# An edge pass that opens with the query rows of its first tiles, the zero fill of the aggregate rows moved to the feed-forward ahead of it

## The chip, the cores and the metric

The kernel runs on one core of a Trainium2 chip. The metric is the device time of one execution in microseconds (us). Five engines work beside each other: TensorE (PE in the profile, its weight loads PEld), VectorE (DVE), ScalarE (ACT), GpSimd (POOL) and SyncE (SP), which here only issues transfers (its queue is SPq in rows). They meet by semaphores.

## The reference, cut to what matters

A graph of 3125 nodes with 256 features and 53125 edges, sorted by destination, goes through four layers, each with a residual: a gated graph network of five steps, a mixture of six experts, an attention over edges, and a switch layer of eight experts. The change bears on the second and the third:

```python
x = x + _L0_ffn_ref(_layernorm(x)[None], ...)[0]         # six experts, the two best of a token
x = x + _L1_gnn_ref(_layernorm(x), ..., src, dst)        # attention over the edges
...
q_att = jnp.einsum('nhd,rhde->rnhe', q, relation_att)
v_msg = jnp.einsum('nhd,rhde->rnhe', v, relation_msg)
attn_score = jnp.sum(q_att[etype, col_idx] * k[row_idx], axis=-1)
score = attn_score * (relation_pri[etype] / SQRT_DK)
m = jax.ops.segment_max(score, col_idx, num_segments=n)
ex = jnp.exp(score - m[col_idx])
denom = jax.ops.segment_sum(ex, col_idx, num_segments=n)
alpha = ex / denom[col_idx]
agg = jax.ops.segment_sum(alpha[..., None] * v_msg[etype, row_idx], col_idx, num_segments=n)
out = _typed_matmul(agg.reshape(n, 256), a_linears, node_type)
```

Here `row_idx` is the source and `col_idx` the destination of an edge, with 4 heads of 64, 8 relations and 4 node types.

## The kernel before, in words

The order of the work is written out by hand: each phase is a block with one program for each engine, with barriers between phases.

**The feed-forward** (`phase_ffn0`) ends in `phase_experts`. TensorE, ScalarE and VectorE loop over five groups of 625 tokens and six experts, with all weights in on-chip memory. Beside them GpSimd and SyncE prepare the attention: GpSimd makes small constants (`nothing` is a row of zeros in each partition, line 1082), SyncE fills `node_dram` (line 1093) and the 3584 rows of `xs_dram` (line 1094) from them, and GpSimd, after waiting for both (line 1084), scatters the node numbers with 25 indirect transfers (line 1086).

**The tables** (`phase_tables`) give each node a query row in `q_dram` and eight rows of keys and values, one for each relation, in `kv_dram`, scattered by GpSimd. The kernel barrier after them is at line 1261.

**The edge pass** (`phase_attend`). The edges are 416 tiles of 128. Four tiles are a *unit*, eight units (u from 0 to 7) an iteration, and there are 13 iterations; the first is written out as "first", then comes a loop, "final" and "tail". For each unit:

- GpSimd gathers four times 128 rows of `kv_dram` (`c_rows`, line 1530). There are buffers for eight units. From iteration 1 on it first waits until the message product of the unit that held the buffer is done (`msg_done`, line 1526).
- SyncE loads four windows of 128 query rows (`c_q_win`, line 1554), eight of which can be held; from the ninth on it waits for TensorE. Since edges are sorted, the 128 destinations of a tile lie in a window from `s.base`, which is read into registers for two units at once (line 78). For every fourth unit it also loads the destination keys of a batch of 16 tiles (`c_key`, line 1547, four transfers).
- VectorE makes the selection of the next unit (`c_sel`, line 1635), a 0/1 matrix of edge by row of the window; TensorE turns it (line 1732), ScalarE copies it back (`c_selT`, line 1571), and TensorE spreads the query rows to the edges (line 1742).
- VectorE multiplies them with the gathered keys (`c_prod`, line 1654) and sums for each head (`c_score`, line 1658).
- After four units the batch of 16 tiles is softmaxed: shifts and scans on VectorE in the step of unit 4 (lines 1670 to 1680), the exponent on ScalarE (line 1598), sums in the step of unit 5 (lines 1687, 1690), shares in that of unit 6 (lines 1697, 1699).
- Six units behind (`BEHIND = 6`), VectorE weighs the gathered values (`c_msg`, line 1646), TensorE sums them by destination (line 1754), and ScalarE writes them to `aggT` (line 1588).

A step of VectorE in the first iteration is: selection of unit u + 1, the batch's part if there is one, the message product of unit u - 6 if there is one, the product of unit u.

`aggT` (in on-chip memory, 128 partitions of 2 x 3264) has to be zero before ScalarE writes to it from unit 6 on. `agg_dram` takes what windows cut off at their borders: its first 3200 rows have to be zero before `phase_borders` scatters to them (line 1894) and `phase_project` reads them (lines 1944, 1945). Before the change the one is zeroed by VectorE (line 1722), and the other is filled from its zeros by SyncE (line 1558), as the first thing on its queue.

Of the kernel before, what the change touches and what calls it, by code (L numbers as in the profile page):

```python
# [17 lines left out]
F32 = mybir.dt.float32  # L18
# [3 lines left out]
N, D, E = 3125, 256, 53125  # L22
TP, NT, GT = 125, 25, 5
P = 128
FH = D // P
ET = -(-E // P)
EC = -(-ET // P)
NPAD = 3200
# [1019 lines left out]
def phase_experts(nc, s, xT, gate, weights):  # L1048
# [4 lines left out]
    with ExitStack() as ctx:  # L1053
# [24 lines left out]
        @block.gpsimd  # L1078
        def _(pool):
            pool.iota(ids[:, :], pattern=[[TP, NT]], base=0, channel_multiplier=1).then_inc(drawn, 1)  # L1080
            pool.memset(away[:, :], NOWHERE).then_inc(drawn, 1)
            pool.memset(nothing[:, :], 0.0).then_inc(drawn, 1)
            pool.wait_ge(drawn, 3)
            pool.wait_ge(filled, 16 * 2)
            for n in range(NT):
                pool.indirect_dma_start(out=s.node_dram, out_offset=bass.IndirectOffsetOnAxis(ap=s.slot[:, n:n + 1], axis=0), in_=ids[:, n:n + 1],
                                        in_offset=None).then_inc(named, 16)
            pool.wait_ge(named, 16 * NT)

        @block.sync  # L1090
        def _(sp):
            sp.wait_ge(drawn, 3)
            sp.dma_start(s.node_dram.rearrange("(p k) o -> p (k o)", p=P), away[:, :]).then_inc(filled, 16)
            sp.dma_start(s.xs_dram.rearrange("(p k) n -> p k n", p=P), nothing[:, :].unsqueeze(1).to_broadcast([P, SORTED, D])).then_inc(filled, 16)

        @block.tensor
# [375 lines left out]
def phase_attend(nc, s, q_dram, kv_dram, agg_dram, aggT, edge_cols, stat):  # L1472

    with ExitStack() as ctx:
        def sb(name, shape, dt=F32):
# [10 lines left out]
        share = sb("share", [P, BT * HEADS])  # L1486
        names = ("up", "zeroed", "idx_ready", "sel_ready", "turned", "selT_ready", "q_done", "prod_done", "red_done", "score_t", "s_step",
                 "ex_done", "alpha_t", "alpha_ready", "msg_done", "agg_done", "win_done", "w_step", "stat_step", "share_done")
        (up, zeroed, idx_ready, sel_ready, turned, selT_ready, q_done, prod_done, red_done, score_t, s_step,
         ex_done, alpha_t, alpha_ready, msg_done, agg_done, win_done, w_step, stat_step, share_done) = (s.sem("c_" + n) for n in names)  # L1490
# [48 lines left out]
        @block.sync  # L1539
        def _(sp):  # L1540
            def windows(j, u, part):
                if u % 4 == 0:
                    k = u // 4

                    wait(sp, s_step, j * (2 * S_STEPS) + (S_STEPS * (k - 2) + 5))
                    for h in range(HEADS):
                        sp.dma_start(key[h * BT:(h + 1) * BT, k, :], s.dst_dram[bass.ds(j * (2 * BT) + k * BT, BT), :]).then_inc(key_in[k], 16)
                if u % 2 == 0:
                    regs[0] = load_columns(nc, SP, s.base, j * (QUADS * 4) + u * 4, 8, N - 1)
                for k in range(4):  # L1550
                    slot = (u * 4 + k) % 8
                    if k % 2 == 0:
                        wait(sp, q_done, j * (QUADS * 2) + (u * 2 + k // 2 - 3))
                    sp.dma_start(q_win[:, slot, :], q_dram[bass.ds(regs[0][slot], P), :]).then_inc(q_in[slot], 16)

            regs = [None]
            sp.wait_ge(up, 3)
            sp.dma_start(agg_dram[0:NPAD].rearrange("(p t) n -> p t n", p=P), aggT[:, 0, 0:D].unsqueeze(1).to_broadcast([P, NT, D])).then_inc(zeroed, 16)
            for u in range(QUADS):
                windows(0, u, "first")  # L1560
            with sp.Fori(1, ITERS) as j:
                for u in range(QUADS):
                    windows(j, u, "inner")
            sp.wait_ge(zeroed, 16)

        @block.scalar
        def _(act):
# [37 lines left out]
            def step(j, u, part):  # L1605
# [7 lines left out]
                if has_messages(u, part):  # L1613
                    if part == "first" and u == BEHIND:
                        act.wait_ge(zeroed, 16)
                    if u % 2 == 0:
# [15 lines left out]
        def _(dve):  # L1632
# [68 lines left out]
            def step(j, u, part):  # L1701
# [14 lines left out]
                if part != "tail":  # L1716
                    multiply(j, u)

            dve.memset(same[:, 0:1], 0.0).then_inc(up, 1)
            dve.memset(same[:, P:P + 1], 0.0).then_inc(up, 1)  # L1720
            select(0, 0)
            dve.memset(aggT[:, :, :], 0.0).then_inc(up, 1)
            dve.wait_ge(up, 3)
            every_step(dve, step)
# [273 lines left out]
def phase_attention(nc, s, a):  # L1998

    q_dram = nc.dram_tensor("q_dram", [QROWS, D], F32, kind="Internal").ap()  # L2000
    kv_dram = nc.dram_tensor("kv_dram", [N * RELS, 2 * D], F32, kind="Internal").ap()
    agg_dram = nc.dram_tensor("agg_dram", [DUMP + 2 * ET, D], F32, kind="Internal").ap()
    stat_dram = nc.dram_tensor("stat_dram", [HEADS, BT * EB * 4], F32, kind="Internal").ap()
# [398 lines left out]
def build(nc, a, out, stop="0123"):  # L2402
    with ExitStack() as ctx:
# [4 lines left out]
        s.node_dram = nc.dram_tensor("node_dram", [SORTED * P, 1], I32, kind="Internal").ap()  # L2408
        s.xs_dram = nc.dram_tensor("xs_dram", [SORTED * P, D], F32, kind="Internal").ap()
        s.dst_dram = nc.dram_tensor("dst_dram", [ET, P], F32, kind="Internal").ap()  # L2410
        s.ends_dram = nc.dram_tensor("ends_dram", [2 * (ET + 1)], F32, kind="Internal").ap()
# [56 lines left out]
```

## Time and profile before

| | us |
|---|---|
| median of 3 runs | 4476.8 |
| lowest and highest run | 4473.59 and 4476.99 |
| the profiled execution, its own time | 4469.06 |
| its span | 4467.3 |
| mean granted clock of TensorE | 0.934 |
| busy: TensorE | 3809.3 (85%) |
| busy: VectorE | 1491.5 (33%) |
| busy: GpSimd | 1057.5 (24%) |
| busy: ScalarE | 856.8 (19%) |

The profile is of one execution; its times are microseconds from the span's start. The shares are means over phases that are limited by different engines, so a change in one phase is read in the rows of that phase.
### The profile page before, as it was taken

The page shows a single profiled execution, that of the slowest core. Times are in us where ns is not written, and L with a number is a line of the kernel's source. Part 1 is how long each engine was busy: PE and PEld are TensorE (multiplying, and loading weights), DVE is VectorE, ACT ScalarE, POOL GpSimd, SP SyncE. Part 2 cuts the span into 40 slices and gives each one's busy share as a digit, 9 for nine tenths or more (in the row PEclk, how much of TensorE's full clock was granted, in tenths as well). Part 3 has the DMA queues.
Part 4 walks back from the last instruction along what each step waited for, and adds up shares of the span by engine and source line. Part 5 has one row for each costly group of instructions (what it writes and reads, how often), then busy time and mean ns, then how long its engine had stood idle before and what let it go on. Part 6 is the DMA issues. An engine that isn't in the chain of part 4 may idle for free. (4 is left out here: it accounts for less than half of the span.)

```text
span 4467.3 us, 43732 instructions
## 1 busy us (share of the span) xinstructions
PE 3809.3 (85%) x13451; PEld 2278.4 (51%) x13451; DVE 1491.5 (33%) x3448; ACT 856.8 (19%) x2436; POOL 1057.5 (24%) x1026
## 2 busy tenths in 40 slices
PE   6678989999999999999999699959958888665793
PEld 3444544545455545555555377744436767533462
DVE  6762011011101010111011533344458898845004
ACT  2100011000101100111000233313324444302221
POOL 4777730000000000000000020022257777401103
PEclk9888999999999999999999799979979999876896
DMA  7784232332132323322332110025578888513222
GB/s 240 258 300 156 82 64 94 103 103 96 66 106 94 103 83 104 102 93 73 116 111 80 60 34 0 0 75 237 243 252 281 281 286 281 173 37 98 84 94 77
DMA packets 377706, 582.86 MB, mean 130 GB/s; under 512 B 78177, under 2 KB 327331, under 8 KB 374322
## 3 DMA queue, kind: packets, MB, share of 16 engines
q1 hardware_dynamic: 262854, 354.26, 23.8%
q0 software_dynamic: 62688, 174.03, 11.6%
q10 hardware_dynamic: 52033, 52.89, 3.9%
q8 instruction: 76, 1.25, 0.1%
q14 instruction: 55, 0.45, 0.0%
HBM read 457.27 MB, written 131.93 MB: 132 GB/s over the span
## 5 line engine op out<-in xcount | busy, mean ns | idle before, releaser
L785 PE MATMUL bank<-a_ring,hr 128*128 128x448 f32 (+1 forms) x2100 | 815.8, 550 | 77.6 <-DMA a_ring<-a_dram 74.7
L785 PEld LDWEIGHTS bank<-a_ring,hr 128*128 128x128 f32 (+1 forms) x2100 | 403.7, 194 | 483.5 <-issue 469.5
L699 DVE SCALAR_TENSOR_TENSOR g_scratch<-bank,b_hh,g_scratch 128x448 f32<-128x448 f32 x70 | 47.9, 684 | 1614.0 <-PE bank L810 1614.0
L785 PE MATMUL bank<-a_ring,x 128*128 128x448 f32 (+1 forms) x1400 | 533.8, 542 | 2.9 <-ACT x L492 2.9
L1530 POOL DMA_INDIRECT c_rows<-kv_dram,c_idx x416 | 451.7, 1086 | 153.2 <-issue 126.2
L423 POOL DMA_INDIRECT a_dram<-wt,addr x416 | 409.6, 985 | 190.7 <-issue 117.5
L1171 POOL MEMSET k_ones<- 125x125 f32 x1 | 0.2, 204 | 1898.1 <-ACTq L1157 1898.1
L785 PEld LDWEIGHTS bank<-a_ring,x 128*128 128x128 f32 (+1 forms) x1400 | 265.0, 190 | 267.4 <-issue 263.5
L810 PE MATMUL bank<-hT,w_hh 128*128 128x448 f32 x840 | 350.6, 540 | 2.9 <-DVE g_scratch L703 2.9
L1754 PE MATMUL bank<-c_sel,c_msg 128*128 128x128 f32 x1664 | 228.3, 294 | 62.9 <-DVE c_msg L1646 60.8
L1754 PEld LDWEIGHTS bank<-c_sel,c_msg 128*128 128x128 f32 x1664 | 208.5, 204 | 87.0 <-issue 52.3
L1742 PE MATMUL bank<-c_q_win,c_selT 128*128 128x256 f32 x832 | 204.5, 389 | 31.8 <-DMA c_q_win<-q_dram 27.8
L810 PEld LDWEIGHTS bank<-hT,w_hh 128*128 128x128 f32 x840 | 156.0, 190 | 144.8 <-issue 139.1
L815 PE MATMUL bank<-x,w_in 128*128 128x448 f32 x504 | 210.0, 539 | 0.0
L1588 ACT COPY aggT<-bank 128x254 f32 x416 | 154.9, 372 | 155.7 <-PE bank L1754 143.7
L1742 PEld LDWEIGHTS bank<-c_q_win,c_selT 128*128 128x128 f32 x832 | 153.9, 196 | 53.0 <-issue 28.3
L1133 ACT ACTIVATE eh<-bank,eb 128x313 f32<-128x313 f32 x240 | 125.3, 522 | 263.1 <-PE bank L1110 263.1
L1151 DVE SCALAR_TENSOR_TENSOR x<-bank,gate_now,x 125x256 f32 x150 | 72.5, 483 | 250.8 <-PE bank L1120 237.8
L1654 DVE TENSOR_TENSOR c_prod<-c_rows,bank 128x512 f32<-128x512 f32 x208 | 133.4, 680 | 61.9 <-DMA c_rows<-kv_dram,c_idx 35.4
L481 ACT ACTIVATE g_scratch<-bank,b_sum 128x448 f32<-128x448 f32 x140 | 88.8, 634 | 325.0 <-PE bank L815 313.7
L1110 PE MATMUL bank<-xT,ew 128*128 x480 | 132.7, 432 | 20.9 <-ACTq L1127 20.9
L815 PEld LDWEIGHTS bank<-x,w_in 128*128 128x128 f32 x504 | 95.8, 190 | 93.7 <-issue 93.7
(374 smaller groups left out, 4618.6 us busy)
## 6 DMA issues: line engine op xcount, KB each, us to landing
a_ring<-a_dram SPq DMA_DIRECT2D x140, 1120.0 KB
c_q_win<-q_dram SPq DMA_DIRECT2D x416, 128.0 KB
a_dram<-zero_row SPq DMA_DIRECT2D x7, 5600.0 KB, 19.6
a_ring<-a_dram ACTq DMA_DIRECT2D x35, 1120.0 KB
said<-kw_dram SPq DMA_DIRECT2D x37, 512.0 KB, 5.5
x_w<-in_L_ffn_w_dram SPq DMA_DIRECT2D x16, 1024.0 KB
g_scratch<-kw_dram SPq DMA_DIRECT2D x19, 512.0 KB, 5.1
a_virt<-a_dram ACTq DMA_DIRECT2D x7, 1300.0 KB
```

Source lines behind the costliest of these rows:

```text
L423: pool.indirect_dma_start(out=s.a_flat, out_offset=bass.IndirectOffsetOnAxis(ap=addr[:, i:i + 1], axis=0), in_=wt[:, i:i + 1], in_offset=N ...
L481: act.activation(gate[:, g, :], gate_bank[g % 3][:, 0:CH], ACT.Sigmoid, bias=b_sum[:, g:g + 1]).then_inc(gate_act, 1)
L785: mm = pe.matmul(agg_bank[n % 2][f][:, 0:CH], hr[l % 2][0:m, t, f * P:(f + 1) * P], ring[0:m, (n * KGS + g) % AG, t % KG, :], start=(t == ...
L810: mm = pe.matmul(gate_bank[g % 3][:, 0:CH], w_hh[:, f, part * P:(part + 1) * P], hT[:, f, now], start=(f == 0), stop=(stop and f == FH - 1))
L815: mm = pe.matmul(gate_bank[g % 3][:, 0:CH], w_in[:, l, f, part * P:(part + 1) * P], agg_of(l, c, f), start=(start and f == 0), stop=(f == ...
L1110: i = pe.matmul(s.bank[nh % HB][:, 0:n], w[layer][:, e, f, m * P:(m + 1) * P], rhs, start=(f == 0), stop=(f == FH - 1))
L1133: act.activation(to, s.bank[n % HB][:, 0:size], ACT.Relu, bias=b[layer][:, e * FH + m:e * FH + m + 1]).then_inc(ev, 1)
L1530: pool.indirect_dma_start(out=rows[:, u, k, :], out_offset=None, in_=kv_dram, in_offset=bass.IndirectOffsetOnAxis(ap=idx[:, u * 4 + k:u * ...
L1588: act.copy(aggT[:, :, bass.ds(base[i % 8] + 1, P - 1)], bank[:, k, :, 1:P]).then_inc(w_step, 1)
L1654: dve.tensor_tensor(prod[:, u % 2, 2 * h:2 * h + 2, :], rows[:, u, 2 * h:2 * h + 2, 0:D], q_bank[(2 * u + h) % 4][:, :].rearrange("p (t n) ...
L1742: i = pe.matmul(q_bank[(2 * u + h) % 4][:, k % 2 * D:(k % 2 + 1) * D], selT[:, u % 2, k, :], q_win[:, slot, :], start=True, stop=True)
L1754: i = pe.matmul(agg_bank[h][:, at:at + P], msg[:, slot % 2, 2 * h + k, f * P:(f + 1) * P], sel[:, slot, 2 * h + k, :], start=True, stop=True)
```

## The change

The zero fill of `agg_dram` leaves the edge pass: SyncE issues it in `phase_experts` behind its two other fills, from the constant `nothing`, and GpSimd's wait there counts three fills instead of two. For that, `agg_dram` is allocated where `xs_dram` is, ahead of the tables in device memory. In the edge pass SyncE starts with the windows of units 0 and 1; the keys of the first batch come behind unit 1, those of the second behind unit 2. VectorE's fill of `aggT` moves behind the product of unit 2, and ScalarE waits for it (`up`) ahead of unit 6. The semaphore `zeroed` is dropped with SyncE's wait at the end.

```diff
--- before.py
+++ after.py
@@ -1081,7 +1081,7 @@
             pool.memset(away[:, :], NOWHERE).then_inc(drawn, 1)
             pool.memset(nothing[:, :], 0.0).then_inc(drawn, 1)
             pool.wait_ge(drawn, 3)
-            pool.wait_ge(filled, 16 * 2)
+            pool.wait_ge(filled, 16 * 3)
             for n in range(NT):
                 pool.indirect_dma_start(out=s.node_dram, out_offset=bass.IndirectOffsetOnAxis(ap=s.slot[:, n:n + 1], axis=0), in_=ids[:, n:n + 1],
                                         in_offset=None).then_inc(named, 16)
@@ -1092,6 +1092,7 @@
             sp.wait_ge(drawn, 3)
             sp.dma_start(s.node_dram.rearrange("(p k) o -> p (k o)", p=P), away[:, :]).then_inc(filled, 16)
             sp.dma_start(s.xs_dram.rearrange("(p k) n -> p k n", p=P), nothing[:, :].unsqueeze(1).to_broadcast([P, SORTED, D])).then_inc(filled, 16)
+            sp.dma_start(s.agg_dram[0:P * NT].rearrange("(p t) n -> p t n", p=P), nothing[:, :].unsqueeze(1).to_broadcast([P, NT, D])).then_inc(filled, 16)
 
         @block.tensor
         def _(pe):
@@ -1484,9 +1485,9 @@
         same, pen = sb("same", [BT * HEADS, P + 1]), sb("pen", [BT * HEADS, P + 1])
         fwd, seg, shifted, ex, total = (sb(n, [BT * HEADS, P]) for n in ("fwd", "seg", "shifted", "ex", "total"))
         share = sb("share", [P, BT * HEADS])
-        names = ("up", "zeroed", "idx_ready", "sel_ready", "turned", "selT_ready", "q_done", "prod_done", "red_done", "score_t", "s_step",
+        names = ("up", "idx_ready", "sel_ready", "turned", "selT_ready", "q_done", "prod_done", "red_done", "score_t", "s_step",
                  "ex_done", "alpha_t", "alpha_ready", "msg_done", "agg_done", "win_done", "w_step", "stat_step", "share_done")
-        (up, zeroed, idx_ready, sel_ready, turned, selT_ready, q_done, prod_done, red_done, score_t, s_step,
+        (up, idx_ready, sel_ready, turned, selT_ready, q_done, prod_done, red_done, score_t, s_step,
          ex_done, alpha_t, alpha_ready, msg_done, agg_done, win_done, w_step, stat_step, share_done) = (s.sem("c_" + n) for n in names)
         row_in = [s.sem(f"c_row_in{u}") for u in range(QUADS)]
         q_in = [s.sem(f"c_q_in{k}") for k in range(8)]
@@ -1538,13 +1539,14 @@
 
         @block.sync
         def _(sp):
+            def keys(j, k):
+                wait(sp, s_step, j * (2 * S_STEPS) + (S_STEPS * (k - 2) + 5))
+                for h in range(HEADS):
+                    sp.dma_start(key[h * BT:(h + 1) * BT, k, :], s.dst_dram[bass.ds(j * (2 * BT) + k * BT, BT), :]).then_inc(key_in[k], 16)
+
             def windows(j, u, part):
-                if u % 4 == 0:
-                    k = u // 4
-
-                    wait(sp, s_step, j * (2 * S_STEPS) + (S_STEPS * (k - 2) + 5))
-                    for h in range(HEADS):
-                        sp.dma_start(key[h * BT:(h + 1) * BT, k, :], s.dst_dram[bass.ds(j * (2 * BT) + k * BT, BT), :]).then_inc(key_in[k], 16)
+                if u % 4 == 0 and part != "first":
+                    keys(j, u // 4)
                 if u % 2 == 0:
                     regs[0] = load_columns(nc, SP, s.base, j * (QUADS * 4) + u * 4, 8, N - 1)
                 for k in range(4):
@@ -1554,14 +1556,13 @@
                     sp.dma_start(q_win[:, slot, :], q_dram[bass.ds(regs[0][slot], P), :]).then_inc(q_in[slot], 16)
 
             regs = [None]
-            sp.wait_ge(up, 3)
-            sp.dma_start(agg_dram[0:NPAD].rearrange("(p t) n -> p t n", p=P), aggT[:, 0, 0:D].unsqueeze(1).to_broadcast([P, NT, D])).then_inc(zeroed, 16)
             for u in range(QUADS):
                 windows(0, u, "first")
+                if u in (1, 2):
+                    keys(0, u - 1)
             with sp.Fori(1, ITERS) as j:
                 for u in range(QUADS):
                     windows(j, u, "inner")
-            sp.wait_ge(zeroed, 16)
 
         @block.scalar
         def _(act):
@@ -1612,7 +1613,7 @@
                         turn_selection(j, u + 1)
                 if has_messages(u, part):
                     if part == "first" and u == BEHIND:
-                        act.wait_ge(zeroed, 16)
+                        act.wait_ge(up, 3)
                     if u % 2 == 0:
                         base[:] = load_columns(nc, ACTIVATION, s.base, j * (QUADS * 4) + (u - BEHIND) * 4, 8, N - 1)
                         last[:] = load_columns(nc, ACTIVATION, s.last, j * (QUADS * 4) + (u - BEHIND) * 4, 8, P - 1)
@@ -1715,12 +1716,13 @@
                         normalise(j, u)
                 if part != "tail":
                     multiply(j, u)
+                if part == "first" and u == 2:
+                    dve.memset(aggT[:, :, :], 0.0).then_inc(up, 1)
 
             dve.memset(same[:, 0:1], 0.0).then_inc(up, 1)
             dve.memset(same[:, P:P + 1], 0.0).then_inc(up, 1)
             select(0, 0)
-            dve.memset(aggT[:, :, :], 0.0).then_inc(up, 1)
-            dve.wait_ge(up, 3)
+            dve.wait_ge(up, 2)
             every_step(dve, step)
 
         @block.tensor
@@ -1999,7 +2001,7 @@
 
     q_dram = nc.dram_tensor("q_dram", [QROWS, D], F32, kind="Internal").ap()
     kv_dram = nc.dram_tensor("kv_dram", [N * RELS, 2 * D], F32, kind="Internal").ap()
-    agg_dram = nc.dram_tensor("agg_dram", [DUMP + 2 * ET, D], F32, kind="Internal").ap()
+    agg_dram = s.agg_dram
     stat_dram = nc.dram_tensor("stat_dram", [HEADS, BT * EB * 4], F32, kind="Internal").ap()
     phase_tables(nc, s, a, q_dram, kv_dram)
     with ExitStack() as ctx:
@@ -2407,6 +2409,7 @@
         s.a_zero = s.a_dram.rearrange("(p r) n -> p r n", p=P)
         s.node_dram = nc.dram_tensor("node_dram", [SORTED * P, 1], I32, kind="Internal").ap()
         s.xs_dram = nc.dram_tensor("xs_dram", [SORTED * P, D], F32, kind="Internal").ap()
+        s.agg_dram = nc.dram_tensor("agg_dram", [DUMP + 2 * ET, D], F32, kind="Internal").ap()
         s.dst_dram = nc.dram_tensor("dst_dram", [ET, P], F32, kind="Internal").ap()
         s.ends_dram = nc.dram_tensor("ends_dram", [2 * (ET + 1)], F32, kind="Internal").ap()
         s.kw_dram = nc.dram_tensor("kw_dram", [2, ET * P], F32, kind="Internal").ap()
```

The change moves instructions at three places. First SyncE at the opening of the edge pass, before (`c_q_win` are the query windows, `c_key` the keys of a batch, `base` the register load):

```order
L1539 UNCONDITIONAL_BRANCH
L1558 DMA agg_dram<-aggT 3200x1x256
L1547 DMA c_key<-dst_dram 16x128 x4
L78 TENSOR_LOAD base
L1554 ISA
L1554 DMA c_q_win<-q_dram 128x256
```

And now:

```order
L1540 UNCONDITIONAL_BRANCH
L78 TENSOR_LOAD base
L1556 ISA
L1556 DMA c_q_win<-q_dram 128x256
...
L1545 DMA c_key<-dst_dram 16x128 x4
L78 TENSOR_LOAD base
```

Eight windows stand ahead of the first keys now, and the fill is gone from this queue.

Second, VectorE at the same opening, before (`c_sel` is the selection, `c_prod` and `c_score` the product of a unit and its sums):

```order
L1635 TENSOR_TENSOR c_sel<-iota_row,dst_rel 128x512
L1722 MEMSET aggT 128x6528
L1635 TENSOR_TENSOR c_sel<-iota_row,dst_rel 128x512
L1654 TENSOR_TENSOR c_prod<-c_rows,bank 128x512 x2
L1658 TENSOR_REDUCE c_score<-c_prod 128x4x4
```

And now, from the selection ahead of unit 2 on:

```order
L1636 TENSOR_TENSOR c_sel<-iota_row,dst_rel 128x512
L1655 TENSOR_TENSOR c_prod<-c_rows,bank 128x512 x2
L1659 TENSOR_REDUCE c_score<-c_prod 128x4x4
L1720 MEMSET aggT 128x6528
L1636 TENSOR_TENSOR c_sel<-iota_row,dst_rel 128x512
L1655 TENSOR_TENSOR c_prod<-c_rows,bank 128x512 x2
L1659 TENSOR_REDUCE c_score<-c_prod 128x4x4
L1636 TENSOR_TENSOR c_sel<-iota_row,dst_rel 128x512
L1671 TENSOR_TENSOR c_same<-c_key 64x127
```

The fill of `aggT` stood between the selections of units 0 and 1; it stands between the product of unit 2 and the selection for unit 4, whose batch opens a step later.

Third, SyncE in the feed-forward, the piece of the difference:

```order
 L1093 DMA node_dram<-away 128x28
 L1094 DMA xs_dram<-nothing 3584x1x256
+L1095 DMA agg_dram<-nothing 3200x1x256
 L1053 UNCONDITIONAL_BRANCH
```

The third fill is the last entry of SyncE's queue in this block.

## Rows read from the trace of the kernel before

**Rows 1.** The page of the whole execution, its first line.

```profile
span 4467.3 us, 43732 instructions
```

**Rows 2.** Windows: stretch, length; busy us (and count) of five engines; PEclk, DMA share, GB/s.

```profile
3260.00:3289.00 29.00, 1.11 (x4) 0.71 (x4) 6.92 (x5) 0.80 (x2) 20.91 (x22) 0.50 0.85 297
3289.00:3321.00 32.00, 23.52 (x94) 16.34 (x95) 23.80 (x36) 6.57 (x14) 9.49 (x10) 0.87 0.74 247
3321.00:3600.00 279.00, 229.88 (x1445) 196.18 (x1444) 248.65 (x362) 132.25 (x612) 218.94 (x198) 0.96 0.87 279
```

**Rows 3.** Groups of GpSimd, from 3260 to 3322, then 3322 to 3860: busy, mean | idle.

```profile
L1530 POOL DMA_INDIRECT c_rows<-kv_dram,c_idx x33 | 31.3, 950 | 36.5 <-DVE c_msg L1646 19.8 <-issue 9.5 <-ACT c_idx L1627 7.3
...
L1530 POOL DMA_INDIRECT c_rows<-kv_dram,c_idx x383 | 420.3, 1097 | 116.7 <-issue 116.7
```

**Rows 4.** Timeline of GpSimd: start, us, engine, line, op, out<-in, xcount [idle before <-releaser].

```profile
3265.26 0.95 POOL L1530 DMA_INDIRECT c_rows<-kv_dram,c_idx  x1 [0.30 <-issue]
...
3275.27 0.95 POOL L1530 DMA_INDIRECT c_rows<-kv_dram,c_idx  x1 [0.31 <-issue]
...
3300.34 0.95 POOL L1530 DMA_INDIRECT c_rows<-kv_dram,c_idx  x1 [0.30 <-issue]
3321.04 0.94 POOL L1530 DMA_INDIRECT c_rows<-kv_dram,c_idx  x1 [19.75 <-DVE c_msg L1646]
...
3857.91 1.12 POOL L1530 DMA_INDIRECT c_rows<-kv_dram,c_idx  x1 [0.31 <-issue]
```

**Rows 5.** Timeline of SyncE's queue, the opening of the edge pass.

```profile
3267.97 0.57 SPq L1558 DMA_DIRECT2D agg_dram<-aggT  x1
3268.59 13.06 SPq L1547 DMA_DIRECT2D c_key<-dst_dram  x4
3284.32 13.73 SPq L1554 DMA_DIRECT2D c_q_win<-q_dram  x16
```

**Rows 6.** Timeline of VectorE and TensorE, the opening of the edge pass.

```profile
3262.44 5.50 DVE L1722 MEMSET aggT<- 128x6528 f32 x1 [1.31 <-issue]
...
3289.07 3.81 PE L1742 MATMUL bank<-c_q_win,c_selT 128*128 128x256 f32 x8 [26.77 <-DMA c_q_win<-q_dram]
...
3291.28 0.69 DVE L1654 TENSOR_TENSOR c_prod<-c_rows,bank 128x512 f32<-128x512 f32 x1 [22.61 <-PE bank L1742]
...
3294.41 1.99 PE L1742 MATMUL bank<-c_q_win,c_selT 128*128 128x256 f32 x8 [0.67 <-ACT c_selT L1571]
```

**Rows 7.** DMA issues: out<-in, engine, op, xcount, KB each, median us to landing.

```profile
xs_dram<-nothing SPq DMA_DIRECT2D x1, 3584.0 KB, 12.2
t_x_rows<-xs_dram SPq DMA_DIRECT2D x28, 128.0 KB, 2.0
agg_dram<-aggT SPq DMA_DIRECT2D x1, 3200.0 KB, 18.9
```

**Rows 8.** Timelines of GpSimd and VectorE late in the loop: a fourth gather, its product.

```profile
3841.19 0.95 POOL L1530 DMA_INDIRECT c_rows<-kv_dram,c_idx  x1 [0.30 <-issue]
...
3846.07 1.28 DVE L1654 TENSOR_TENSOR c_prod<-c_rows,bank 128x512 f32<-128x512 f32 x2 [0.82 <-DMA c_rows<-kv_dram,c_idx]
```

**Rows 9.** Timeline of VectorE from unit 4's opening to the first messages.

```profile
3306.70 0.68 DVE L1635 TENSOR_TENSOR c_sel<-iota_row,dst_rel 128x512 f32<-128x512 f32 x1
...
3309.67 1.27 DVE L1654 TENSOR_TENSOR c_prod<-c_rows,bank 128x512 f32<-128x512 f32 x2
3310.97 1.22 DVE L1658 TENSOR_REDUCE c_score<-c_prod 128x16 f32<-128x1024 f32 x1
...
3318.85 1.23 DVE L1646 TENSOR_TENSOR c_msg<-c_rows,c_alpha 128x1024 f32<-128x1024 f32 x1
```

**Rows 10.** Feed-forward: timeline of GpSimd, first and last scatter (of 25), and a window.

```profile
2589.71 1.23 POOL L1086 DMA_INDIRECT node_dram<-ids,slot  x1 [13.57 <-DMA xs_dram<-nothing]
...
2625.68 1.19 POOL L1086 DMA_INDIRECT node_dram<-ids,slot  x1 [0.30 <-issue]
...
2640.00:2962.00 322.00, 320.58 (x1315) 247.58 (x1313) 117.66 (x271) 102.35 (x196) 0.00 (x0) 1.00 0.00 0
```

## The prediction

> **What bounds the kernel now.** I read the page first for the whole: 4467.3 us of span [rows 1]. Then the edge pass (`phase_attend`, from 3260, its last gather at 3858) in the windows view, at its opening and in its loop [rows 2]. In the first 29 us TensorE works 1.11 us and VectorE 6.92, at the lower clock; in the next 32 us TensorE works 23.5; from 3321 to 3600 VectorE is 89% busy and TensorE 82%, and nothing starves. So two things have to be told apart: what delays the opening, and whether a delay of the opening reaches the end.
>
> The end first. GpSimd issues all 416 gathers of key and value rows (line 1530), four to a unit of four edge tiles. Its groups [rows 3] show 33 gathers up to 3322 with one real wait, 19.8 us on the first messages (`c_msg`), and 383 after it with 116.7 us of idle, all "issue", that is 0.30 us a gather and no wait at all. GpSimd is what paces the pass, and what moves its restart moves the end. It restarts at 3321.04 and starts its last gather at 3857.91 [rows 4]: 383 intervals of 1.402 us. In the opening an interval is 1.25 us (3265.26 to 3275.27 is eight).
>
> Why it stands still: the gathers of iteration 1 take over the row buffers of unit 0, so they wait until the first message product is done. The timeline of SyncE shows what holds that back [rows 5]. The queue begins with the zero fill at 3267.97, behind VectorE's 5.50 us fill of `aggT` from which it reads. The four small key loads behind the fill take 13.06 us to issue, and only then come a register load (a gap of 2.67 us) and at 3284.32 the first query window. TensorE gets it at 3289.07 after 26.77 us of idle, VectorE multiplies at 3291.28 after 22.61 us [rows 6]. The gathered rows are not what is late here (unit 0's fourth gather started at 3265.26 [rows 4]): the query windows alone are.
>
> **The change, part by part.**
>
> The query windows. SyncE now opens with the register load. At the barrier's end, about 3260.3, 2.7 us for that load gives the first window at 3263.0. A load of 128 KB lands 2.0 us after its issue elsewhere [rows 7], so TensorE could start near 3265 instead of 3289. But this removes the query windows as the limit, it doesn't give 24 us: next late are the gathered rows themselves. A unit's product needs its fourth gather. In the full pass a fourth gather that started at 3841.19 let the product start at 3846.07, 4.9 us later, with an idle of 0.82 us before it that the row data ended [rows 8]. With 4.9 us the product of unit 0 starts at 3265.26 + 4.9 = 3270.2, and the next ones 5.01 us apart. Unit 2, whose fourth gather starts at 3275.27, has its product at 3280.2. The first windows and the first gathers will share the DMA engines; those moved 297 GB/s before with the fill's 3200 KB among it [rows 2], which was more than they get now.
>
> The `aggT` fill. It moves behind unit 2's product. That product, both halves and the sum, takes 2.5 us (3309.67 to 3312.19 in [rows 9]), so the fill runs from 3282.7 to 3288.2. Before, it stood in front of the queue; now it stands in VectorE's, and unit 3's product, whose fourth gather starts at 3280.3, with its rows there at 3285.2, waits for it. Behind it: the selection of unit 4 (0.7 us), the product of unit 3 (2.5 us), to 3291.3. From there to the first message the work is that of before between 3306.70 and 3318.85, 12.15 us [rows 9]: the rest of the batch (softmax steps, ScalarE's table load, products 4 and 5), at VectorE, TensorE and ScalarE's mutual pace. Rows of units 4 and 5 are there by 3290.2 and 3295.2, before their products want them. That puts the first message at 3303.5, and GpSimd starts 2.19 us after it as before (3318.85 to 3321.04) [rows 4, 9]: **3305.7**. Its 32 free gathers end at 3301.3, so about 4 us of its wait stay.
>
> TensorE's clock. After 26.77 idle us the first eight matmuls took 3.81 us, at the granted clock of 0.5 (1.2 GHz); the next eight, for the same work, 1.99 us [rows 6]. Behind the moved fill TensorE has been idle for 5 us and more, and its first eight may be slow again: 1.8 us more, restart at 3307.5. I take the middle, **3306.5**. The gain is 3321.04 - 3306.5 = **14.5 us**, between 13.5 and 15.3 by this step alone.
>
> The gathers after the restart. They stretch from 950 to 1097 ns in the mean once VectorE's message products run [rows 3]; these come no earlier than the restart, so the first 32 keep 1.25 us and the 384 others the pace that they had. Cost nothing, by the same neighbours as before. The keys, now behind the first eight windows and in between, are four loads of 8 KB each wanted at about 3292; without the fill ahead, their issue can't take 13 us.
>
> The zero fill in the feed-forward. It is a third transfer, 3200 KB, on SyncE's queue behind the one of 3584 KB whose landing GpSimd awaited for 13.57 us; GpSimd then issues 25 small scatters, the last at 2625.68 [rows 10]. The new fill adds between 12.2 us (the landing time of the neighbour of 3584 KB, [rows 7]) and 18.9 us (its own, beside the gathers, [rows 7]), so the scatters end near 2645. GpSimd is empty from 2640 to 2962, while TensorE is 99.6% busy there with operands in on-chip memory and a DMA share of 0.00. 300 us hide it. Price nothing; without that cover it would be the 12 to 19 us. SyncE has no work behind it in this block. The wait of ScalarE before unit 6 is now on the `aggT` fill, done 18 us earlier; SyncE's last wait for the fill is gone and never was late.
>
> Sum: the profiled execution took 4469.06 us for its 4467.3 us of span; less 14.5 gives 4454.6. The median of the runs is 4476.8, so the forecast for a median is 4476.8 - 14.5 = **4462.3 us**. What a measurement can tell from no change is about 0.2%, or 9 us.
>
> **Bounds and rivals.**
>
> A. The full wait goes (0.12). If the message chain ends by 3301.3, GpSimd never stops: 3321.04 - 3301.6 = 19.4 us, 4457.4. It needs the moved fill to hide in VectorE's waits for rows. Of its 5.5 us, only 2.5 do (3282.7 to 3285.2), so it would take 4 us less elsewhere in the chain.
>
> B. TensorE stays slow through the opening (0.13). Units 5.01 us apart leave it idle between them, where it had caught up in one stretch at 0.87 before [rows 2]. Two spreads of eight matmuls (1.8 us each) and two turns of four (0.5 us each) on the chain cost 4.6 us against 3305.7: restart at 3310.3, gain 10.7, 4466.1. The Trainium skill, in "TensorE: Matmul & The Clock Gate", Part 1, says that an array that has idled runs at 1.2 GHz until it has been busy for a while; by that rule, work that comes in small portions pays the lower clock again and again, and the sum would be B's. The trace agrees for the one long idle; from 3321 on, with short idles, the granted clock was 0.96 [rows 2].
>
> C. Part is given back later (0.09). The pass runs at a DMA share of 0.87 [rows 2]; if the restart falls in a denser moment, or rows land later with the tables 4232 KB further up in device memory (the aggregate rows are allocated ahead of them now), the gathers' pace changes. At 1.420 instead of 1.402 us, 6.9 us are lost, the gain is 7.6: 4469. Against: no gather after 3322 had another gap before it than its own 0.30 us [rows 3].
>
> D. Slower than before (0.05). The same shift of addresses, more: GpSimd's interval decides times 384. The gain of 14.5 is used up at +0.038 us an interval, and 9 us more, +0.061 us (1.463 us), give 4486. Nothing in the trace shows an interval that depends on addresses: the longer mean after 3322 (1097 against 950 ns) sets in where VectorE's message products do.
>
> That the change doesn't do what it says can be left out: the orders of SyncE and VectorE show the windows first and one fill of `aggT` behind the third product.
>
> **How the numbers follow.** The forecast, a gain of 12 to 17.5 us, has 0.61. With A and B faster by over 0.2% has 0.86, C gives 0.09 within 0.2%, D 0.05. For 8 in 10 the range needs A's end (4457) and reaches past B (4466). I add some 3 us on either side, as executions of the same kernel lie up to 7.9 us apart (4469.06 and 4476.99), and leave D and part of C out: **4453 to 4470**.
>
> **What would show it.** Right: first window issued near 3263, TensorE's first spread before 3268; products of units 0 to 2 about 5 us apart, each ended by row data; the `aggT` fill from about 3283 to 3288; GpSimd with one wait of about 5 us and its 33rd gather near 3306.5; the last near 3843.4; feed-forward of unchanged length. Wrong: a second wait of GpSimd on messages, a mean of the later gathers above 1110 ns, or a 33rd gather behind 3312.

## The result, and the profile after

22 runs of each kernel, taken in turn: 4469.3 us after (4461.96 to 4475.82), 4476.77 us before (4469.3 to 4486.28). The ratio is 0.9983, with an interval of 0.9976 to 0.9989: 7.6 us faster (4.9 to 10.7), where 14.5 were forecast. It is faster beyond its interval, and 0.17% where the text took 0.2% as the least that can be told. The time lies in the range of 4453 to 4470, near its upper end. The profiled execution of after took 4475.82 us for a span of 4473.8, so the two profiled executions, 4469.06 and this one, stand the wrong way round; the comparison is made phase by phase, each from its own start.

SyncE's queue in the opening of the edge pass, after (answers to [rows 5]):

```profile
3271.13 3.99 SPq L1556 DMA_DIRECT2D c_q_win<-q_dram  x8
3275.17 2.60 SPq L1545 DMA_DIRECT2D c_key<-dst_dram  x4
```

TensorE there (answers to [rows 6]):

```profile
3273.28 2.04 PE L1744 MATMUL bank<-c_q_win,c_selT 128*128 128x256 f32 x4 [1.11 <-DMA c_q_win<-q_dram]
...
3285.93 3.78 PE L1744 MATMUL bank<-c_q_win,c_selT 128*128 128x256 f32 x8 [0.68 <-ACT c_selT L1572]
...
3301.77 3.39 PE L1744 MATMUL bank<-c_q_win,c_selT 128*128 128x256 f32 x8 [0.68 <-ACT c_selT L1572]
...
3311.43 3.68 PE L1744 MATMUL bank<-c_q_win,c_selT 128*128 128x256 f32 x8 [0.67 <-ACT c_selT L1572]
```

The pass starts at 3270.2 here (3260.4 before). The first window is issued 0.9 us later, not 2.7: the register load stands in that time, and was slow only in its old place. Eight windows and four keys are out in 6.6 us, and TensorE waits 1.11 us instead of 26.77. VectorE, after (answers to [rows 6, 9]):

```profile
3280.95 1.28 DVE L1655 TENSOR_TENSOR c_prod<-c_rows,bank 128x512 f32<-128x512 f32 x2 [9.35 <-DMA c_rows<-kv_dram,c_idx]
...
3290.04 1.28 DVE L1655 TENSOR_TENSOR c_prod<-c_rows,bank 128x512 f32<-128x512 f32 x2 [1.64 <-DMA c_rows<-kv_dram,c_idx]
3291.36 1.22 DVE L1659 TENSOR_REDUCE c_score<-c_prod 128x16 f32<-128x1024 f32 x1
3293.89 5.50 DVE L1720 MEMSET aggT<- 128x6528 f32 x1 [1.31 <-PE bank L1744]
3299.30 0.63 DVE L1636 TENSOR_TENSOR c_sel<-iota_row,dst_rel 128x512 f32<-128x512 f32 x1
...
3302.29 0.73 DVE L1636 TENSOR_TENSOR c_sel<-iota_row,dst_rel 128x512 f32<-128x512 f32 x1
...
3305.82 0.41 DVE L1677 TENSOR_TENSOR_SCAN c_fwd<-c_pen,bank 64x128 f32<-64x128 f32 x1 [2.35 <-PE bank L1768]
...
3312.35 1.29 DVE L1655 TENSOR_TENSOR c_prod<-c_rows,bank 128x512 f32<-128x512 f32 x2 [1.54 <-DMA c_rows<-kv_dram,c_idx]
...
3316.26 1.22 DVE L1647 TENSOR_TENSOR c_msg<-c_rows,c_alpha 128x1024 f32<-128x1024 f32 x1
```

Products now wait for gathered rows, as forecast. The fill stands behind unit 2's product, 1.31 us after its end, and the first message comes 46.0 us after the pass's start (58.5 before, some 43 forecast). GpSimd, after (answers to [rows 4]):

```profile
3292.03 0.95 POOL L1531 DMA_INDIRECT c_rows<-kv_dram,c_idx  x1 [0.30 <-issue]
3293.28 7.46 POOL L1531 DMA_INDIRECT c_rows<-kv_dram,c_idx  x1 [0.30 <-issue]
3301.05 0.95 POOL L1531 DMA_INDIRECT c_rows<-kv_dram,c_idx  x1 [0.30 <-issue]
...
3318.61 0.95 POOL L1531 DMA_INDIRECT c_rows<-kv_dram,c_idx  x1 [0.30 <-issue]
3319.86 0.95 POOL L1531 DMA_INDIRECT c_rows<-kv_dram,c_idx  x1 [0.30 <-issue]
```

The sum did not have this. The 18th gather takes 7.46 us instead of 0.95: it is *held*, in the time of VectorE's fill. With it the 32 free gathers end so late that the 33rd, at 3319.86, has no wait at all. It stands 49.6 us after the pass's start, where before it stood at 60.7 and 46.1 was forecast. The groups of GpSimd up to 3320 and from there on, after (answer to [rows 3]):

```profile
L1531 POOL DMA_INDIRECT c_rows<-kv_dram,c_idx x33 | 39.8, 1205 | 17.1 <-issue 9.8 <-ACT c_idx L1628 7.4
...
L1531 POOL DMA_INDIRECT c_rows<-kv_dram,c_idx x384 | 420.2, 1094 | 121.0 <-issue 117.9 <-DVE c_msg L1647 3.1
```

The wait of 19.8 us on messages is gone; in the loop GpSimd keeps its mean (1094 ns, before 1097) and has two waits, of 1.5 and 3.1 us. The windows view of after (answers to [rows 2, 10]):

```profile
3270.00:3299.00 29.00, 17.61 (x48) 12.00 (x48) 15.15 (x16) 2.76 (x6) 22.52 (x18) 0.62 0.81 265
3299.00:3331.00 32.00, 25.77 (x124) 20.88 (x124) 26.34 (x42) 11.57 (x44) 24.99 (x24) 0.81 0.80 256
3331.00:3610.00 279.00, 226.93 (x1415) 192.95 (x1414) 248.20 (x360) 130.65 (x604) 217.49 (x199) 0.96 0.87 281
2655.00:2972.00 317.00, 316.08 (x1296) 243.98 (x1294) 114.01 (x262) 101.65 (x195) 0.00 (x0) 1.00 0.00 0
```

TensorE does its work of the opening at a granted clock of 0.62 and 0.81, where it did most of it at 0.87 before. In the feed-forward (timeline of GpSimd, after):

```profile
2611.21 1.22 POOL L1086 DMA_INDIRECT node_dram<-ids,slot  x1 [24.55 <-DMA agg_dram<-nothing]
...
2647.22 1.19 POOL L1086 DMA_INDIRECT node_dram<-ids,slot  x1 [0.30 <-issue]
```

GpSimd waits 24.55 us for the fills instead of 13.57, so 11 us more, and is done at 2648.4, with 320 us of cover left. From `ids` to the first instruction of the tables it is 387.8 us in both profiles.

The whole pass, to the first instruction of the next phase, took 617.6 us, before 623.9. But the experts, which stand ahead of everything that the change does in time, start at 2586.2 instead of 2575.7. That is either chance or a part of the change that acts earlier, and needed runs.

### The profile page after: what moved, and what is told of

Read it like the earlier page. It is cut to its first block and busy times, and to the rows that moved or that the text cites. A ratio compares the mean times of both kernels' runs of the same rounds, so it can differ in the third digit from the quotient of the medians.

```text
span 4473.8 us, 43731 instructions
## 1 busy us (share of the span) xinstructions
PE 3823.2 (85%) x13451; PEld 2288.1 (51%) x13451; DVE 1491.2 (33%) x3448; ACT 857.2 (19%) x2436; POOL 1063.5 (24%) x1026
## 3 DMA queue, kind: packets, MB, share of 16 engines
q8 instruction: 76, 1.25, 0.1%
```

## The experiments

All ratios are to the kernel before, run beside them on the same chip. Where an experiment changes the changed kernel, its diff is against that.

**Is it the same again?** The changed kernel, unedited.

> The changed kernel once more, for a second profile. If what its first profile showed belongs to it (theory 1), the gather that ran beside the aggT fill is again held for some 7 us instead of 0.95, the 33rd gather starts 49 to 50 us after the pass's first instruction (before: 60.7), and the pass takes 616 to 619 us (before: 623.9). If it was an accident of that execution (theory 2), the held gather is gone and the 33rd starts at 46 to 48 us. The waits of 1.5 and 3.1 us that GpSimd had in the loop come again in the same place only if they belong to the kernel. Time against before: ratio near 0.998 in both.

Ratio 0.9987 (0.9978 to 0.9996). The 18th gather took 7.76 us, the 33rd stood at 49.2 us, the pass took 614.1: the held gather belongs to the kernel. The loop's small waits came at other gathers, and the kernel before has such waits too in a second profile (1.8 and 1.5 us), so they don't. The experts started at 2586.6 again.

**The fill of `aggT` back in its old place.**

```diff
             select(0, 0)
-            dve.wait_ge(up, 2)
+            dve.memset(aggT[:, :, :], 0.0).then_inc(up, 1)
+            dve.wait_ge(up, 3)
...
-                if part == "first" and u == 2:
-                    dve.memset(aggT[:, :, :], 0.0).then_inc(up, 1)
```

> The changed kernel with VectorE's fill of aggT where it stood before, ahead of unit 0's product, while the rows of unit 0 are not there yet. Theory 1 (the moved fill costs the opening its 5.5 us on VectorE and holds a gather): no gather above 1.5 us in the first 32, first message 5 to 6 us earlier than in the changed kernel, at some 40 us, the 33rd gather at 41 to 43 us with a wait of under 2 us, so 7 to 8 us gained on the changed kernel and some 15 us on before, ratio to before 0.9966. Theory 2 (the loop gives back what the opening gains, since VectorE and GpSimd are nearly matched there): the 33rd gather comes early too, but the pass takes no less than 616 us and the ratio stays at 0.998.

Ratio 0.9975 (0.9966 to 0.9984). The first message stood at 40.3 us and the 33rd gather at 42.6, 7 us earlier than in the changed kernel, as theory 1 says. VectorE's fill and the third gather in this kernel:

```profile
3274.19 5.50 DVE L1723 MEMSET aggT<- 128x6528 f32 x1 [1.31 <-issue]
```

```profile
3275.77 0.95 POOL L1531 DMA_INDIRECT c_rows<-kv_dram,c_idx  x1 [0.31 <-issue]
```

The four gathers that lie inside the fill take 0.94 to 0.97 us here, and none of the first 32 took over 1.40. In the idle time before the first rows the fill is free. The ratio is not the 0.9966 expected: the opening gained its 7 us, the pass took 613.1, but the total lacked some, with the experts at 2587.5. The timed runs alone don't part this kernel from the changed one, whose interval (0.9978 to 0.9996) overlaps; the rows do.

**The fill on ScalarE.**

```diff
             turn_selection(0, 0)
+            act.copy(aggT[:, :, :], s.zero[:, 0:1].unsqueeze(2).to_broadcast([P, FH, AGGC])).then_inc(up, 1)
             every_step(act, step)
...
-                if part == "first" and u == 2:
-                    dve.memset(aggT[:, :, :], 0.0).then_inc(up, 1)
```

> The changed kernel with aggT zeroed by ScalarE behind its first turned selection, by a copy of a zero. Theory 1: as with the fill back on VectorE's opening, 33rd gather at 41 to 43 us, no gather held, 7 to 8 us gained on the changed kernel; the copy takes about 5 us of ScalarE before unit 1's selection is wanted. If any long write of aggT held the gather, whichever engine makes it, one of the first 32 gathers is again above 5 us. Theory 2: ratio to before stays at 0.998.

Ratio 0.9973 (0.9964 to 0.9982), the 33rd gather at 42.7 us, none of the first 32 above 1.68. Theory 1 again: the pass took 608.3 us, where theory 2 (the loop gives back what the opening gains) wanted no less than 616.

**The allocation alone.** The kernel before, with the diff's other half:

```diff
         s.xs_dram = nc.dram_tensor("xs_dram", [SORTED * P, D], F32, kind="Internal").ap()
+        s.agg_dram = nc.dram_tensor("agg_dram", [DUMP + 2 * ET, D], F32, kind="Internal").ap()
...
-    agg_dram = nc.dram_tensor("agg_dram", [DUMP + 2 * ET, D], F32, kind="Internal").ap()
+    agg_dram = s.agg_dram
```

> The kernel before with the aggregate rows allocated ahead of the tables, and nothing else, as the change does. Theory 1: addresses don't matter, ratio 0.999 to 1.001, loop from the 33rd to the last gather 537 us within 2. The rival that says that the shifted tables cost the loop its pace: the loop takes 3 us more or longer (540) and the ratio is 1.0007 or above.

Ratio 1.0013 (1.0004 to 1.0022): 5.8 us slower, with no instruction changed. The rival's sign, but not its place: the loop took 537.8 us, within what theory 1 expected. What is late is the first phase; the experts start at 2590.9. `agg_dram`, 4232 KB, stands ahead of `dst_dram`, `ends_dram` and `kw_dram` now, and `kw_dram` is what the first phase reads its edge words from. The DMA issues of three kernels, KB and median landing (`said` and `g_scratch` are where the first phase loads edge words to). Before:

```profile
said<-kw_dram SPq DMA_DIRECT2D x37, 512.0 KB, 5.5
g_scratch<-kw_dram SPq DMA_DIRECT2D x19, 512.0 KB, 5.1
```

After:

```profile
said<-kw_dram SPq DMA_DIRECT2D x37, 512.0 KB, 7.2
g_scratch<-kw_dram SPq DMA_DIRECT2D x19, 512.0 KB, 6.7
```

The allocation alone:

```profile
said<-kw_dram SPq DMA_DIRECT2D x37, 512.0 KB, 7.3
g_scratch<-kw_dram SPq DMA_DIRECT2D x19, 512.0 KB, 6.7
```

**The kernel before once more**, for the spread between executions.

> The kernel before once more, for a second profile of its own and as a null comparison. Ratio 0.999 to 1.001. Theory (the aggregate rows ahead of the other device tables slow the first phase): the loads of the edge words said<-kw_dram and g_scratch<-kw_dram land in 5.5 and 5.1 us as in the first profile, not in the 7 and 6.6 us of the kernels that have the other allocation, and the experts start within 3 us of 2576. Rival (their late start, 2581 to 2591 against 2576, is the spread between executions): landings or start come out as in those.

Ratio 0.9996 (0.9985 to 1.0007); experts at 2577.8, landings 5.2 and 5.8 us. The edge pass took 629.0 here against 623.9, with a loop of 541.6 against 536.9: one profile of a loop is good to some 5 us, so its small differences are read in no kernel of this study.

**The old allocation under the change.**

```diff
-        s.agg_dram = nc.dram_tensor("agg_dram", [DUMP + 2 * ET, D], F32, kind="Internal").ap()
...
         s.kw_dram = nc.dram_tensor("kw_dram", [2, ET * P], F32, kind="Internal").ap()
+        s.q_dram = nc.dram_tensor("q_dram", [QROWS, D], F32, kind="Internal").ap()
+        s.kv_dram = nc.dram_tensor("kv_dram", [N * RELS, 2 * D], F32, kind="Internal").ap()
+        s.agg_dram = nc.dram_tensor("agg_dram", [DUMP + 2 * ET, D], F32, kind="Internal").ap()
```

> The changed kernel with the tables allocated in the order of before (the aggregate rows last), and nothing else. If the allocation ahead costs the first phase its 5 to 10 us: landings of the kw_dram loads back at 5.5 and 5.1 us, experts start near 2576, edge pass 614 to 618 us as in the changed kernel, ratio to before 0.9970 to 0.9978 where the changed kernel has 0.9983 and 0.9987. If the allocation doesn't matter: ratio 0.998 to 0.999 and landings near 7 us.

Ratio 0.9979 (0.9970 to 0.9988), between what the two theories expected, and by itself not apart from the changed kernel's. The landings are back:

```profile
said<-kw_dram SPq DMA_DIRECT2D x37, 512.0 KB, 5.1
g_scratch<-kw_dram SPq DMA_DIRECT2D x19, 512.0 KB, 5.5
```

The experts started at 2582.4, halfway. One profile doesn't settle it; all fourteen do better. In the seven with the allocation of before, GpSimd's first instruction of the experts stands at 2575.7 to 2582.5, mean 2579.3, with `said` landing in 5.1 to 6.3 us; in the seven with `agg_dram` ahead at 2581.1 to 2590.9, mean 2586.2, with 6.4 to 7.3 us. That is 6.9 us for the allocation. The wait shows it as well: VectorE's idle time in the first phase that loads from `kw_dram` ended is 71 to 76 us in the first seven and 77 to 84 in the others, 8 us more in the mean. So what the allocation costs is shown, and where; why is not.

**Both repairs**, run twice (the fill on ScalarE, allocation of before).

> Both repairs together: allocation as before and aggT zeroed by ScalarE. If the two costs are independent, 10 to 12 us less than the changed kernel: edge pass 608 to 613 us, ratio to before 0.9955 to 0.9965. If the allocation doesn't matter, as with the fill on ScalarE alone: 0.9973.

> The kernel with aggT zeroed by ScalarE and the allocation of before once more, since its first interval came from few runs. 0.9955 to 0.9970 if the two costs add; above 0.9975 would say that its first 0.9957 was luck.

Ratios 0.9957 (0.9944 to 0.9971) and 0.9956 (0.9942 to 0.9970): 19 us faster than before, and 12 us or more faster than the changed kernel's 0.9983 to 0.9987. Alone, the fill on ScalarE had gained 4 to 6 us and the old allocation 2 to 4, so neither repair takes away from the other. With the fill back on VectorE instead:

> The change with the fill of aggT on VectorE where it stood before, and the allocation of before. Both costs gone: 33rd gather at 42 to 44 us, no gather held, experts start at 2576 to 2583, ratio to before 0.9955 to 0.9970, the same as with the fill on ScalarE (0.9957). If the fill on VectorE ahead of the products still costs something that ScalarE's doesn't: 0.9975, as memset_back had.

Ratio 0.9966 (0.9952 to 0.9979), 33rd gather at 42.4 us; not apart from ScalarE's, nor from the 0.9975 of the other expectation.

**Was the move to the feed-forward needed?** The kernel before with the new order of SyncE's queue, and the zero fill behind the first keys.

```diff
             for u in range(QUADS):
                 windows(0, u, "first")
+                if u in (1, 2):
+                    keys(0, u - 1)
+                if u == 1:
+                    sp.wait_ge(up, 3)
+                    sp.dma_start(agg_dram[0:NPAD].rearrange("(p t) n -> p t n", p=P), aggT[:, 0, 0:D].unsqueeze(1).to_broadcast([P, NT, D])).then_inc(zeroed, 16)
```

> The kernel before with only the order of SyncE's queue changed: eight query windows, then the first keys, then the zero fill of the aggregate rows in the edge pass (fill of aggT on VectorE and allocation as before). If moving the fill into the feed-forward was needed, the fill's 19 us beside the gathers hold back rows of units 1 to 3 and the later windows: their products come 3 us or more late, the 33rd gather starts at 46 us or later after the pass's first instruction (memset_back: 42.6), ratio 0.998. If the order of the queue alone is what counts, the 33rd gather starts at 43 us and the ratio is 0.9965 to 0.997, with nothing moved to the feed-forward.

Ratio 0.9987 (0.9978 to 0.9996), 33rd gather at 51.1 us with a wait of 9.70. Against the kernel that has the fill in the feed-forward and else the same (33rd gather at 42.4 us, ratio 0.9966) the move was needed. But the ratio is no worse than that of the change as it was made (0.9983 and 0.9987), which lost by the fill of `aggT` and the allocation what the move gained. SyncE's queue there:

```profile
3269.92 0.59 SPq L1564 DMA_DIRECT2D agg_dram<-aggT  x1
3271.30 13.52 SPq L1555 DMA_DIRECT2D c_q_win<-q_dram  x4
```

The four small windows behind the fill take 13.52 us to issue, as the keys took 13.06 before [rows 5]. The fill's price is this stall of whatever stands behind it; this order moves it to unit 2. A place further back in the queue, or another engine's queue, wasn't tried.

**What holds a gather?** The changed kernel with `u == 0` and with `u == 1` in place of `u == 2`.

> The changed kernel with the fill of aggT behind the product of unit 0 instead of unit 2, for one profile. Theory H1 (a fill of VectorE that starts while a gather is in flight holds that gather to its own end, wherever it is): some gather near the 10th takes over 4 us. Theory H2 (it is the 18th or 19th gather that is sensitive, whatever VectorE does): no gather between the 2nd and the 16th above 1.6 us. Either way the fill is out of the chain's way sooner than behind unit 2: first message at 40 to 43 us after the pass's first instruction.

> The same with the fill behind the product of unit 1. H1: a gather near the 13th or 14th takes over 4 us, unless the fill happens to start in one of the 0.30 us gaps between gathers, when none is held. H2: none before the 18th. First message at 42 to 45 us.

The 11th gather took 6.98 us in the one, the 15th 7.23 in the other, so it is the fill's place and not the gather's number. The first message stood at 45.9 and 45.8 us, not at the 40 to 45 expected and hardly earlier than the 46.0 of the changed kernel: behind each of the first three products the fill costs about the same. VectorE and GpSimd in the first:

```profile
3285.34 5.50 DVE L1720 MEMSET aggT<- 128x6528 f32 x1 [1.31 <-PE bank L1744]
3290.76 0.63 DVE L1636 TENSOR_TENSOR c_sel<-iota_row,dst_rel 128x512 f32<-128x512 f32 x1
```

```profile
3285.22 6.98 POOL L1531 DMA_INDIRECT c_rows<-kv_dram,c_idx  x1 [0.30 <-issue]
```

The gather ends at 3292.20, 0.81 us after the end not of the fill but of the selection behind it (3291.39). In the changed kernel it is the same: the selection ends at 3299.93, the gather at 3300.74, 0.81 later. And in the loop of before, a gather that runs into a message product ends at the same distance. VectorE and GpSimd, before:

```profile
3323.04 1.22 DVE L1646 TENSOR_TENSOR c_msg<-c_rows,c_alpha 128x1024 f32<-128x1024 f32 x1
```

```profile
3323.55 1.53 POOL L1530 DMA_INDIRECT c_rows<-kv_dram,c_idx  x1 [0.30 <-issue]
```

3324.26 and 3325.08: 0.82 us. Selection and message product take both inputs from SBUF (the on-chip memory beside PSUM), as do a few small operations of the softmax; the product for the scores has one input in PSUM, and its sum has one input. In the loop a gather is held when it starts inside such an operation.

That doesn't explain a gather that starts before the fill, 5 to 6 us ahead of the selection. One reading is that a selection queued behind another operation holds a gather already while that other one runs. Before and in `memset_back`, where no gather was held, `wait_ge(up, 3)` stands between fill and selection. But other rows speak against it. A selection also stands without a gap behind the sum of a product. VectorE and GpSimd, before, where no wait stands between the two:

```profile
3293.64 1.22 DVE L1658 TENSOR_REDUCE c_score<-c_prod 128x16 f32<-128x1024 f32 x1
3294.78 0.68 DVE L1635 TENSOR_TENSOR c_sel<-iota_row,dst_rel 128x512 f32<-128x512 f32 x1
```

```profile
3294.05 0.95 POOL L1530 DMA_INDIRECT c_rows<-kv_dram,c_idx  x1 [0.30 <-issue]
```

The gather starts in the sum, runs into the selection and is not held. In the fourteen profiles 1063 gathers start in such a sum, 27 of them with no wait seen between it and the selection, and none took over 0.96 us. The other reading, the one called H1 above, is that a fill that starts while a gather is in flight holds it. `memset_back` doesn't refute that, as its fill at 3274.19 falls into a gap between two gathers, of which this is the first:

```profile
3273.18 1.00 POOL L1531 DMA_INDIRECT c_rows<-kv_dram,c_idx  x1 [7.35 <-ACT c_idx L1628]
```

In all six profiles with VectorE's fill ahead of the products it starts 0.01 to 0.02 us after the first gather's end, and no gather is held; in all five that have it behind a product a gather is in flight when it starts, and is held. But H1 alone says neither why gathers that start inside the fill aren't held nor why the held one waits for the selection's end. No run has a fill that starts over a running gather with a wait behind it, or one that starts in a gap with the selection right behind it. So the held gather and what it costs are shown; its cause is open.

## Why the prediction came out as it did

- **The query windows were the limit, and the gathered rows came next: right.** First window 0.9 us after the pass's start (2.7 forecast), first product at 10.7 us (9.8 forecast), later ones ended by row data.
- **What moves GpSimd's restart moves the end: right.** The 33rd gather came 11 us earlier (60.7 to 49.6 us), and the pass was 6.3 and, by the mean of two profiles each, 10.6 us shorter (626.5 and 615.9) for a restart 10.3 us earlier.
- **The restart, "3305.7" and then "3306.5": mis-sized by 3.5 us** (49.6 and 49.2 us after the start against 46.1). Unit 2's product ended on time (22.4 us after the start, 22.3 forecast). The sum then had the right 5.5 us of fill, but not the 1.31 us of idle time ahead of it, which [rows 6] show. From the selection ahead of unit 5 to the first message 13.97 us were needed instead of 12.15, of which 1.54 were a wait for row data. With that message at 46.0 and the 2.2 us behind it the restart would have stood at 48.2. And the sum took its first 32 gathers as free to 3301.3, "the first 32 keep 1.25 us": one of them was held by 6.5 us, which made GpSimd itself the last, at 49.6.
- **TensorE's clock: rival B's clock came, its price did not decide.** Of the spreads behind the fill two took 3.39 and 3.68 us and one 1.99, as [rows 6] had for the second. But in the 13.97 us VectorE waited 2.35 us for TensorE, where it had waited 2.13 in the 12.15 of before, and at the end GpSimd was not waiting for this chain. That B's restart (49.9 us after the start) and its gain of 10.7 lie next to what was measured is luck. The granted clock was 0.62 and 0.81 in the opening, a mixture of the two levels of 1.2 and 2.4 GHz, and 0.96 in the loop with its short idles. That agrees with the Trainium skill ("TensorE: Matmul & The Clock Gate", Part 1), by which an array that has idled runs at the lower level until it has been busy for a while.
- **The zero fill in the feed-forward, priced at nothing: right**, with 320 us of cover left; it added 11 us to GpSimd's wait there, where 12.2 to 18.9 were forecast.
- **The allocation, rivals C and D: the step that failed.** The text looked for its effect in the edge pass ("the gathers' pace changes") and gave it 14% in all; it is in the first phase, whose loads to `said` land 1.4 us later in the mean. 6.9 us by the profiles, 5.8 (1.8 to 9.9) by the timed kernel that has it alone. Rival C's gain of 7.6 and its 4469 are what was measured, but by luck: it wanted gathers at a longer interval, and they kept their mean.
- **The signs.** A second wait of GpSimd on messages was named as a sign of being wrong. There is one, of 3.1 us in the loop; as the kernel before has such waits too in its second profile, it tells nothing. The other two signs did not show: the later gathers' mean is 1094 ns, and the 33rd came 49.6 us after the start, ahead of the 51.6 that 3312 stands for.

Together: 14.5 forecast, less 3.5 for the restart, less 5.8 to 6.9 for the allocation, gives 4 to 5; 7.6 (4.9 to 10.7) was measured, and the difference of some 3 us stays open. The direction and the mechanism of the opening held, the size was half, and the chances spoke too surely: the gain lies outside the 12 to 17.5 us that had 0.61, and just under the text's own 0.2%. That the time still fell into the range, by 0.7 us, is partly luck, as the range left out what the allocation cost.

## What to carry to other kernels

When a resource's queue opens with a big transfer, read how long the small ones behind it take to issue, and move the big one to a phase where nothing stands behind it. Put a filler into the idle time that is left before data come, not between products that are paced by an engine that can be held. A diff that declares a device tensor earlier moves all that follow: check the landing of transfers in phases that the change doesn't name.

## What the runs showed of the hardware that was not expected

- Loads from `kw_dram` (512 KB) to `said` land in 5.1 to 6.3 us (median of a profile) in seven profiles, and in 6.4 to 7.3 in the seven with 4232 KB more allocated ahead of it; those to `g_scratch` in 5.1 to 6.1 and 5.8 to 6.9. `place_alone` changes nothing else. Why an address should matter was not looked into.
- An indirect gather of 0.95 us took 6.98 to 7.76 us in five profiles of four kernels, beside a fill of 5.50 that started over it and had a selection behind it. The Trainium skill, in "SBUF — State Buffer", "Who interferes with whom", says that a VectorE instruction with two SBUF inputs contends with a GpSimd instruction that reads SBUF. The traces agree, with gathers that end 0.81 to 0.82 us after such an operation. It also says that one with at most one input in SBUF, outside the modes that use both port pairs, doesn't contend, which agrees with the four gathers of 0.94 to 0.97 us inside the fill of `memset_back`. A gather that already runs when a selection starts was not held anywhere else (1032 cases, none above 0.96 us); beside the fill it was.
- SyncE's first window stood behind a gap of 2.67 us with a register load in the old order [rows 5], and goes out 0.9 us after the pass's start as the first of its queue.
